# Self-attention's value projection, before the loop over units or inside it

## The chip, the cores and the metric

The kernel runs on one core of one Trainium2 chip. The metric is the device time of one execution in microseconds (us). Unless marked otherwise, times below are from the start of the profiled span.

## The reference

The program is one layer of a perceiver-like network, on `x` of 2 x 256 tokens with 512 features, in float32. Three sublayers follow each other, each added to `x`: a cross-attention to 2 x 4096 context rows, a causal self-attention with linear position biases (ALiBi), and a grouped-query attention with a mixture of 16 experts. Only the second matters here:

```
q, k, v = h @ Wq.T + bq, h @ Wk.T + bk, h @ Wv.T + bv     # h = layernorm(x); 16 heads of 32
scores = q k^T / sqrt(32), masked above the diagonal, + -slope * |i - j|
x = x + (softmax(scores) @ v) @ Wo.T + bo
```

The values `v` enter behind the softmax only; scores need `q` and `k` alone.

## The kernel before

Five blocks run one after the other (queries, cross-attention, self-attention, grouped-query attention, experts). Inside a block each engine has its own instruction stream, written out by hand, and runs it in order; engines meet through semaphores (`wait_ge`, `then_inc`). A block's instructions start when the block before is done on every engine.

The self-attention block is `self_block`, L505 to L739. Its steps:

- The cross-attention's result is turned, divided by its sums and added to `x` (L548 to L556, L654 to L660); layer norm (L557 to L561); PE turns the normed rows and DVE stores them as `hT` (L562 to L565).
- Projections on PE: `q` transposed into banks 4 to 7 and `k` transposed into banks 0 to 3 (L668 to L672), then `v` into banks 4 to 7 (L673 to L677), one bank of 128 x 512 for each of the four row tiles. DVE stores `q` with bias and scale (L567 to L569) and `v` with bias (L570 to L572); ScalarE stores `k` (L614 to L617). PE's `v` number i waits only until bank 4 + i has been read as `q`. Then PE waits for all four `k` and for all four `q` and all four `v` (L678, L679).
- The loop over 16 units, a unit being two heads of one batch row (the list `units`). Each unit goes: scores on PE (`scores`, L681 to L692, banks 0 to 2 in turn for its two heads); bias, mask and maximum on DVE (`bias_and_max`, L574 to L583, into the tile `sa_s`); exponent and sums on ScalarE (`exponent`, L619 to L629); inverse of the sums on DVE (`invert_sums`, L585 to L589); product on POOL (L537 to L541); transposes on PE (`transposes`, L695 to L705, banks 3 and 4 or 5 and 6); the copy from PSUM (`columns`), by ScalarE for every third unit and by DVE for the others. Each two units, `weigh_values` (L707 to L721) multiplies with the values into bank 7, and ScalarE stores the result (`store_heads`).
- PE's order in the loop (L725 to L732): in step n the scores of unit n + 1, the transposes of unit n - 2, and in even steps from 4 on the weighing of a pair. The scores of a unit wait for the bias of the first head of the unit before (`biased_done`), as they write its bank again. DVE's order (L598 to L604): in step n the copy of unit n - 3, bias and maximum of unit n, inverse of unit n - 1.
- The output projection (L733 to L739) and its addition to `x` on DVE.

The block's own SyncE stream only starts loads of the next block's weights. The tile `sa_s` lies where `hT` lies (`hT` is no longer read once the loop starts); the products `sa_p` lie in the space of the cross-attention's sums `acc`.

Of the kernel before, what the change touches and what calls it, by code (L numbers as in the profile page):

```python
# [13 lines left out]
F32 = mybir.dt.float32  # L14
F16 = mybir.dt.float16
U32 = mybir.dt.uint32
ALU = mybir.AluOpType
# [3 lines left out]
P = 128  # L21
B = 2
S = 256
E = 512
TOK = B * S
QT = TOK // P
EC = E // P
# [477 lines left out]
def self_block(nc, d, m, ps, r, loaded, prefetch):  # L505
# [3 lines left out]
    xnT_in_psum, hT_ready, proj_in_psum = sem("sa_xnT_in_psum"), sem("sa_hT_ready"), sem("sa_proj_in_psum")  # L509
    qv_ready, k_ready, scores_done, biased_done = sem("sa_qv_ready"), sem("sa_k_ready"), sem("sa_scores_done"), sem("sa_biased_done")  # L510
# [5 lines left out]
    HC = P // AD  # L516
    units = [(b, hp) for b in range(B) for hp in range(AH // 2)]
    N = len(units)
    W = S + P
    on_act = lambda n: n % 3 == 2  # L520
    by_act = lambda n: sum(on_act(k) for k in range(n + 1))
# [2 lines left out]
    with nc.Block(no_gpsimd_drain=True) as block:  # L524
# [18 lines left out]
        @block.vector  # L543
        def _(dve):
            own = Steps(vec_step)
            for i in range(QT):

                dve.wait_ge(att_in_psum, i + 1)  # L548
                heads = ps[:, 2 * i:2 * i + 2, :].rearrange("p a (h w) -> p (a h) w", w=32)
                own.mark(dve.reciprocal(r.recip[:, :], heads[:, :, XD]))  # L550
                own.wait(dve)
                own.mark(dve.tensor_tensor(r.att[:, :].rearrange("p (h k) -> p h k", h=XH), heads[:, :, 0:XD],
                                           spread(r.recip[:, :], 2, XD), ALU.mult))
                own.wait(dve)
                own.mark(dve.tensor_tensor(m.x[:, i, :], m.x[:, i, :], r.att[:, :], ALU.add))
                own.wait(dve)  # L556
            norm_stats_vector(dve, m, m.x, own, stats_ready)  # L557
            dve.wait_ge(rstd_ready, 1)
            for i in range(QT):
                dve.tensor_scalar(r.xn[:, i, :], m.x[:, i, :], m.mv[:, i, 0:1], m.rstd[:, i:i + 1],  # L560
                                  ALU.subtract, ALU.mult).then_inc(xn_ready, 1)  # L561
            for i in range(QT):  # L562
                dve.wait_ge(xnT_in_psum, i + 1)
                dve.tensor_copy(r.hT[:, :, i * P:(i + 1) * P],
                                ps[:, i, :].rearrange("p (c t) -> p c t", c=EC)).then_inc(hT_ready, 1)  # L565
            dve.wait_ge(loaded, 16 * m.n_self_loads)
            for o in range(EC):  # L567
                dve.wait_ge(proj_in_psum, o + 1)
                dve.tensor_scalar(r.qT[:, o, :], ps[:, 4 + o, :], r.bq[:, o:o + 1], AD ** -0.5, ALU.add, ALU.mult).then_inc(qv_ready, 1)  # L569
            for o in range(EC):  # L570
                dve.wait_ge(proj_in_psum, 2 * EC + o + 1)
                dve.tensor_tensor(r.v[:, o, :], ps[:, 4 + o, :], r.bv[:, :], ALU.add).then_inc(qv_ready, 1)  # L572

            def bias_and_max(n):  # L574
                dve.wait_ge(scores_done, n + 1)
                if n >= 2:
                    dve.wait_ge(exp_done, n - 1)
                for e in range(2):
                    dve.scalar_tensor_tensor(r.s[:, n % 2, e, :], r.rel[:, :], -slopes[2 * units[n][1] + e], ps[:, (2 * n + e) % 3, 0:W],
                                             ALU.mult, ALU.add).then_inc(biased_done, 1)  # L580
                dve.wait_ge(biased_done, 2 * n + 2)
                dve.tensor_reduce(r.negmax[:, n % 2, 0:2], r.s[:, n % 2, :, 0:S], AX.X, ALU.max, negate=True)
                dve.tensor_reduce(r.negmax[:, n % 2, 2:4], r.s[:, n % 2, :, S:W], AX.X, ALU.max, negate=True).then_inc(max_done, 1)  # L583

            def invert_sums(n):  # L585
                dve.wait_ge(exp_done, n + 1)
                if n >= 2:
                    dve.wait_ge(probs_ready, n - 1)
                dve.reciprocal(r.recips[:, n % 2, :], r.sums[:, n % 2, :]).then_inc(recip_ready, 1)  # L589

            def columns(n):
                dve.wait_ge(pT_in_psum, n + 1)
                if n >= 4:
                    dve.wait_ge(av_done, n // 2 - 1)
                bank = 3 + 2 * (n % 2)
                dve.tensor_copy(r.pT[:, n % 4, :], ps[:, bank:bank + 2, :].rearrange("p a b -> p (a b)")[:, 0:2 * W]).then_inc(pT_ready, 1)

            for n in range(N + 3):  # L598
                if valid(n - 3) and not on_act(n - 3):
                    columns(n - 3)  # L600
                if valid(n):
                    bias_and_max(n)
                if valid(n - 1):
                    invert_sums(n - 1)  # L604
            for i in range(QT):
                dve.wait_ge(out_in_psum, i + 1)
                dve.tensor_tensor(r.att[:, :], ps[:, i % 2, :], r.bo[:, :], ALU.add).then_inc(out_read, 1)
                dve.wait_ge(out_read, i + 1)
                own.mark(dve.tensor_tensor(m.x[:, i, :], m.x[:, i, :], r.att[:, :], ALU.add))
                own.wait(dve)  # L610
# [42 lines left out]
        def _(pe):  # L653
            for i in range(QT):  # L654
                b, t = i // (S // P), i % (S // P)
                for half in range(2):
                    for g in range(GROUPS):
                        at = (B * half + b) * 2 * E + g * S + t * P
                        last = pe.transpose(ps[:, 2 * i + half, g * P:(g + 1) * P], m.acc[:, at:at + P], m.ident[:, :])
# [8 lines left out]
            for w, bank0 in ((r.wq, 4), (r.wk, 0)):  # L668
                for o in range(EC):
                    for c in range(EC):  # L670
                        last = pe.matmul(ps[:, bank0 + o, :], w[:, c, o * P:(o + 1) * P], r.hT[:, c, :], start=c == 0, stop=c == EC - 1)
                    last.then_inc(proj_in_psum, 1)  # L672
            for i in range(QT):  # L673
                pe.wait_ge(qv_ready, i + 1)
                for c in range(EC):
                    last = pe.matmul(ps[:, 4 + i, :], r.hT[:, c, i * P:(i + 1) * P], r.wv[:, c, :], start=c == 0, stop=c == EC - 1)
                last.then_inc(proj_in_psum, 1)  # L677
            pe.wait_ge(k_ready, EC)  # L678
            pe.wait_ge(qv_ready, 2 * EC)  # L679

            def scores(n):  # L681
                b, hp = units[n]
# [12 lines left out]
            def transposes(n):  # L695
                pe.wait_ge(probs_ready, n + 1)
                if n >= 2:
                    if on_act(n - 2):
                        pe.wait_ge(pT_by_act, by_act(n - 2))
                    else:  # L700
                        pe.wait_ge(pT_ready, n - 1 - by_act(n - 2))

                for k, (e, at) in enumerate(((0, S), (0, 0), (1, S), (1, 0), (0, P), (1, P))):
                    last = pe.transpose(ps[:, 3 + 2 * (n % 2) + k // 4, (k % 4) * P:(k % 4 + 1) * P], r.p[:, n % 3, e, at:at + P], m.ident[:, :])
                last.then_inc(pT_in_psum, 1)  # L705

            def weigh_values(q):  # L707
                b, c = units[2 * q][0], units[2 * q][1] // 2
                pe.wait_ge(pT_ready, 2 * q + 2 - by_act(2 * q + 1))
                if by_act(2 * q + 1):  # L710
                    pe.wait_ge(pT_by_act, by_act(2 * q + 1))
                if q >= 1:
                    pe.wait_ge(oT_ready, q)
                for k in range(HC):
                    rows, h, pT = slice(AD * k, AD * (k + 1)), HC * c + k, r.pT[:, (2 * q + k // 2) % 4, :]
                    pe.matmul(ps[rows, 7, 0:S], r.v[:, 2 * b, h * AD:(h + 1) * AD], pT[:, (k % 2) * S:(k % 2 + 1) * S],
                              start=True, stop=False, tile_position=(0, AD * k), skip_group_check=True)
                for k in range(HC):
                    rows, h, pT = slice(AD * k, AD * (k + 1)), HC * c + k, r.pT[:, (2 * q + k // 2) % 4, :]
                    last = pe.matmul(ps[rows, 7, P:S], r.v[:, 2 * b + 1, h * AD:(h + 1) * AD], pT[:, 2 * S + (k % 2) * P:2 * S + (k % 2 + 1) * P],  # L720
                                     start=False, stop=True, tile_position=(0, AD * k), skip_group_check=True)  # L721
                last.then_inc(av_done, 1)
# [3 lines left out]
            for n in range(N + 3):  # L726
                if valid(n + 1):
                    scores(n + 1)
                if valid(n - 2):
                    transposes(n - 2)  # L730
                if n >= 4 and n % 2 == 0:
                    weigh_values(n // 2 - 2)  # L732
            pe.wait_ge(oT_ready, N // 2)  # L733
# [703 lines left out]
def build(nc, d):  # L1437
# [18 lines left out]
    a = Arena(nc, keep.end)  # L1456
# [48 lines left out]
    s.att = a.take("sa_att", [P, E], F32)  # L1505
    s.recip = a.take("sa_recip", [P, XH], F32)
    s.oT = a.take("sa_oT", [P, EC, TOK], F32)
    s.s = Arena(nc, a.end).take("sa_s", [P, 2, 2, S + P], F32)
    s.hT = a.take("sa_hT", [P, EC, TOK], F32)
    s.qT = a.take("sa_qT", [P, EC, TOK], F32)  # L1510
    s.kT = a.take("sa_kT", [P, EC, TOK], F32)
    s.v = a.take("sa_v", [P, QT, E], F32)
    s.p = Arena(nc, keep.end).take("sa_p", [P, 3, 2, S + P], F32)
    assert keep.end + 3 * 2 * (S + P) * 4 <= acc_end
    s.pT = a.take("sa_pT", [P, 4, 2 * (S + P)], F32)
    s.negmax = a.take("sa_negmax", [P, 2, 4], F32)
    s.sums = a.take("sa_sums", [P, 2, 4], F32)
# [182 lines left out]
```

## Time and profile before

| | us |
|---|---|
| median of 3 runs | 1650.7 (1650.6 to 1663.2) |
| the profiled execution's own time | 1655.0 |
| its span | 1653.2 |

| busy | share of the span |
|---|---|
| PE (TensorE matmul) | 92% |
| ACT (ScalarE) | 63% |
| DVE (VectorE) | 62% |
| PEld (TensorE weight load, beside PE) | 54% |
| POOL (GpSimd) | 42% |

The self-attention block takes about 840 to 988 us of the span. Busy shares are means over stages with different limits; matmuls are pipelined and their ends are modelled, so a busy PE is not PE at its peak. A float32 matmul shows as two in the trace, so 16 matmuls of a projection are counted as 32. PEclk is the TensorE clock that was granted, as a share of its higher level (1.00 is 2.4 GHz, 0.50 is 1.2 GHz). A releaser behind `<-` is what ended the idle time before an instruction.

### The profile page before, as it was taken

The numbers are of one execution on the slowest core, as the hardware profiler recorded it, in microseconds if no ns is written. First come the engines' busy times: TensorE is split into PE (matmuls) and PEld (weight loads), VectorE is DVE, ScalarE is ACT, GpSimd is POOL, SyncE is SP. The second block draws the span as 40 slices with busy tenths as digits, with TensorE's granted clock in tenths as the row PEclk, the third lists the DMA queues.
The fourth block names the chain that finished last, engine by engine and source line by source line (L and its number), as shares of the span: only waits on it lengthen the run. The fifth ranks groups of instructions, "written<-read, shape, count | busy, mean of one in ns | idle before, by whom it ended". The sixth has DMA issues, their size and how long they took to land. (4 is left out here: it accounts for less than half of the span.)

```text
span 1653.2 us, 36665 instructions
## 1 busy us (share of the span) xinstructions
PE 1521.7 (92%) x14882; PEld 885.2 (54%) x14882; DVE 1025.4 (62%) x1792; ACT 1042.3 (63%) x1624; POOL 698.9 (42%) x313
## 2 busy tenths in 40 slices
PE   4899999999999999999969878989998789999996
PEld 2455555555555555555434534544443777888875
DVE  5655555555555555555542644358830799999895
ACT  3688888888888888888821521248931455665553
POOL 1455555555555555555500312320001244567775
PEclk8999999999999999999989578999999699999998
DMA  3111111113211111111040001000011488989995
GB/s 127 52 46 46 42 45 46 46 45 140 73 46 46 41 44 46 46 46 40 8 166 0 1 20 82 0 1 1 1 52 43 178 289 310 335 298 315 320 312 151
DMA packets 35878, 163.28 MB, mean 99 GB/s; under 512 B 4480, under 2 KB 4864, under 8 KB 26368
## 3 DMA queue, kind: packets, MB, share of 16 engines
q1 hardware_dynamic: 26928, 105.63, 18.4%
q0 software_dynamic: 8784, 55.32, 11.0%
q8 instruction: 119, 1.95, 0.5%
q14 instruction: 47, 0.39, 0.1%
HBM read 151.49 MB, written 9.44 MB: 97 GB/s over the span
## 5 line engine op out<-in xcount | busy, mean ns | idle before, releaser
L359 POOL TENSOR_TENSOR krstd<-kvar,neg_half 128x16 f32<-128x16 f32 x128 | 417.9, 3265 | 392.8 <-DVE kvar L374 392.8
L338 ACT ACTIVATE probs<-ps 128x1024 f32<-128x1024 f32 x512 | 495.8, 1025 | 123.9 <-PE ps L467 123.9
L482 PE MATMUL ps<-probs,v 128*17 128x256 f32 x4096 | 245.7, 380 | 0.0
L441 PE MATMUL ps<-w_hi,ctx_hi 128*128 128x512 f16 x512 | 195.3, 381 | 5.3 <-DVE ctx_lo L365 2.8
L443 PE MATMUL ps<-w_hi,ctx_lo 128*128 128x512 f16 x512 | 194.0, 379 | 0.0
L442 PE MATMUL ps<-w_lo,ctx_hi 128*128 128x512 f16 x512 | 194.0, 379 | 0.0
L1380 PE MATMUL ps<-mo_blockT,mo_w_hi 128*128 128x128 f16 x992 | 169.6, 220 | 1.6 <-ACT mo_blockT L1148 1.1
L1381 PE MATMUL ps<-mo_blockT,mo_w_hi 128*128 128x128 f16 x992 | 169.6, 220 | 0.0
L1382 PE MATMUL ps<-mo_blockT,mo_w_lo 128*128 128x128 f16 x992 | 169.6, 220 | 0.0
L1208 DVE SCALAR_TENSOR_TENSOR mo_w_lo<-mo_w_raw,mo_w_hi 128x2048 f16<-128x2048 f32 x62 | 150.1, 2421 | 21.2 <-ACT mo_w_hi L1142 21.1
L482 PEld LDWEIGHTS ps<-probs,v 128*17 128x17 f32 x4096 | 107.4, 97 | 103.3 <-DVE v L385 25.1
L467 PE MATMUL ps<-q,kT 64*128 64x256 f16 x2048 | 157.3, 272 | 4.9 <-ACT probs L338 4.7
L370 DVE TENSOR_REDUCE kss<-ksq 128x16 f32<-128x256 f32 x128 | 53.7, 419 | 163.1 <-ACT ksq L325 163.1
L1142 ACT ACTIVATE mo_w_hi<-mo_w_raw 128x2048 f16<-128x2048 f32 x62 | 118.1, 1905 | 53.7 <-DMA mo_w_raw<-in_experts,mo_w_row 52.8
L380 DVE TENSOR_SCALAR kraw<-ps 128x256 f32<-128x256 f32 x128 | 54.4, 425 | 148.9 <-PE ps L443 148.9
L1075 POOL TENSOR_SCALAR mo_w_hi<-mo_w_raw 128x2048 f16<-128x2048 f32 x31 | 82.3, 2655 | 127.6 <-DMA mo_w_raw<-in_experts 99.8
L467 PEld LDWEIGHTS ps<-q,kT 64*128 64x128 f16 x2048 | 78.4, 94 | 79.9 <-issue 53.4
L1380 PEld LDWEIGHTS ps<-mo_blockT,mo_w_hi 128*128 128x128 f16 x992 | 97.6, 98 | 2.2 <-ACT mo_blockT L1148 1.4
L1382 PEld LDWEIGHTS ps<-mo_blockT,mo_w_lo 128*128 128x128 f16 x992 | 97.7, 98 | 0.0
L1381 PEld LDWEIGHTS ps<-mo_blockT,mo_w_hi 128*128 128x128 f16 x992 | 97.6, 98 | 0.0
L441 PEld LDWEIGHTS ps<-w_hi,ctx_hi 128*128 128x128 f16 x512 | 49.8, 97 | 78.1 <-issue 29.8
L365 DVE SCALAR_TENSOR_TENSOR ctx_lo<-ctx_raw,ctx_hi 128x512 f16<-128x512 f32 x128 | 90.4, 707 | 1.8 <-ACT ctx_hi L319 1.8
(246 smaller groups left out, 2758.9 us busy)
## 6 DMA issues: line engine op xcount, KB each, us to landing
ctx_raw<-in_ctx SPq DMA_DIRECT2D x128, 256.0 KB, 2.6
mo_w_raw<-in_experts SPq DMA_DIRECT2D x16, 2048.0 KB, 8.5
mo_w_raw<-in_experts SPq DMA_DIRECT2D x16, 1024.0 KB, 8.3
ga_wq<-in_ffn_wq SPq DMA_DIRECT2D x1, 4096.0 KB, 16.2
ga_wo<-in_ffn_wo SPq DMA_DIRECT2D x1, 4096.0 KB, 12.5
wkv_raw<-in_xattn_wkv SPq DMA_DIRECT2D x1, 2048.0 KB, 11.6
out<-x SPq DMA_DIRECT2D x5, 256.0 KB, 6.5
x<-in_x SPq DMA_DIRECT2D x1, 1024.0 KB, 5.2
```

What stands on the lines that cost most here:

```text
L338: act.activation(r.probs[:, (n % 2) * GROUPS + g, :], score_ps[g % 2].rearrange("p a b -> p (a b)"), ACT.Exp, scale=XD ** -0.5).then_inc(e ...
L359: pool.tensor_tensor(r.krstd[:, :], r.kvar[:, :], m.neg_half[:, 0:SH], ALU.pow).then_inc(krstd_done, 1)
L441: pe.matmul(kv_ps, x_hi, r.w_hi[:, at], start=c == 0, stop=False)
L442: pe.matmul(kv_ps, x_hi, r.w_lo[:, at], start=False, stop=False)
L443: last = pe.matmul(kv_ps, x_lo, r.w_hi[:, at], start=False, stop=c == EC - 1)
L467: last = pe.matmul(score_ps[g % 2][:, e, k * S:(k + 1) * S], r.kT[rows, n % KTRING, pair * P:(pair + 1) * P], r.q[rows, at:at + S], start= ...
L482: last = pe.matmul(acc[g // 2][32 * k:32 * k + VW, (g % 2) * S:(g % 2 + 1) * S], r.v[:, n % VRING, g * GH + k, :], r.probs[:, (n % 2) * GR ...
L1142: act.activation(r.w13_hi[v % 2][:, at], r.w13_raw[v % 2][:, at], ACT.Copy, scale=W_SCALE).then_inc(hi13_done, 1)
L1208: dve.scalar_tensor_tensor(r.w13_lo[v % 2][:, at], r.w13_raw[v % 2][:, at], W_SCALE, r.w13_hi[v % 2][:, at], ALU.mult, ALU.subtract).then_ ...
L1380: pe.matmul(out, w_hi, x_hi[:, c * P:(c + 1) * P], start=c == 0, stop=False)
L1381: pe.matmul(out, w_hi, x_lo[:, c * P:(c + 1) * P], start=False, stop=False)
L1382: last = pe.matmul(out, w_lo, x_hi[:, c * P:(c + 1) * P], start=False, stop=c == EC - 1)
```

## The change

The value projection leaves its place ahead of the loop. Its four groups of four matmuls become a function `values(i)`, called in the first four steps of PE's loop, behind that step's scores and transposes; the stores become `store_values(i)` in DVE's loop, one step later, behind the inverse of the sums. Since the loop's banks are in use by then, the groups write banks 7, 5, 7 and 7. Groups 2 and 3 wait for stores 1 and 2; `weigh_values` waits for all four stores. The wait ahead of the loop asks for the four `q` only. As `hT` is now read in the loop, `sa_s` moves to the space behind `sa_p`.

```diff
+    V_BANK = [7, 5, 7, 7]
...
-            for o in range(EC):
-                dve.wait_ge(proj_in_psum, 2 * EC + o + 1)
-                dve.tensor_tensor(r.v[:, o, :], ps[:, 4 + o, :], r.bv[:, :], ALU.add).then_inc(qv_ready, 1)
+
+            def store_values(i):
+                dve.wait_ge(proj_in_psum, 2 * EC + i + 1)
+                dve.tensor_tensor(r.v[:, i, :], ps[:, V_BANK[i], :], r.bv[:, :], ALU.add).then_inc(qv_ready, 1)
...
                 if valid(n - 1):
                     invert_sums(n - 1)
+                if 0 <= n - 1 < QT:
+                    store_values(n - 1)
...
-            for i in range(QT):
-                pe.wait_ge(qv_ready, i + 1)
+            def values(i):
+                pe.wait_ge(qv_ready, EC + (i if i >= 2 else 0))
                 for c in range(EC):
-                    last = pe.matmul(ps[:, 4 + i, :], r.hT[:, c, i * P:(i + 1) * P], r.wv[:, c, :], start=c == 0, stop=c == EC - 1)
+                    last = pe.matmul(ps[:, V_BANK[i], :], r.hT[:, c, i * P:(i + 1) * P], r.wv[:, c, :], start=c == 0, stop=c == EC - 1)
                 last.then_inc(proj_in_psum, 1)
             pe.wait_ge(k_ready, EC)
-            pe.wait_ge(qv_ready, 2 * EC)
+            pe.wait_ge(qv_ready, EC)
...
             def weigh_values(q):
                 b, c = units[2 * q][0], units[2 * q][1] // 2
+                pe.wait_ge(qv_ready, EC + QT)
...
                     scores(n + 1)
                 if valid(n - 2):
                     transposes(n - 2)
+                if 0 <= n < QT:
+                    values(n)
...
-    s.s = Arena(nc, a.end).take("sa_s", [P, 2, 2, S + P], F32)
...
-    assert keep.end + 3 * 2 * (S + P) * 4 <= acc_end
+    s.s = Arena(nc, keep.end + 3 * 2 * (S + P) * 4).take("sa_s", [P, 2, 2, S + P], F32)
+    assert keep.end + 5 * 2 * (S + P) * 4 <= acc_end
```

## Rows read from the trace of the kernel before

**Rows 1.** The page: engines' busy time (share of span), and granted clock in 40 slices.

```profile
PE 1521.7 (92%) x14882; PEld 885.2 (54%) x14882; DVE 1025.4 (62%) x1792; ACT 1042.3 (63%) x1624; POOL 698.9 (42%) x313
...
PEclk8999999999999999999989578999999699999998
```

**Rows 2.** Windows: length, then PE, PEld, DVE, ACT, POOL busy; PEclk, DMA share, GB/s.

```profile
840.00:859.00 19.00, 7.36 (x48) 6.75 (x48) 15.12 (x29) 0.00 (x0) 1.20 (x2) 0.73 0.88 359
859.00:873.00 14.00, 13.89 (x33) 6.24 (x34) 2.31 (x4) 0.00 (x0) 0.00 (x0) 1.00 0.01 2
873.00:886.00 13.00, 13.00 (x32) 5.83 (x31) 0.75 (x1) 2.06 (x3) 0.00 (x0) 1.00 0.00 0
886.00:901.00 15.00, 14.57 (x34) 6.09 (x33) 2.46 (x4) 0.69 (x1) 0.00 (x0) 1.00 0.00 0
901.00:911.00 10.00, 7.00 (x38) 5.17 (x38) 7.07 (x16) 5.59 (x24) 3.23 (x4) 0.62 0.00 0
911.00:920.00 9.00, 6.57 (x32) 4.85 (x36) 7.12 (x16) 3.81 (x17) 3.23 (x4) 0.50 0.01 3
...
930.00:940.00 10.00, 9.41 (x54) 6.42 (x52) 5.79 (x14) 6.56 (x26) 4.84 (x6) 0.50 0.00 0
...
950.00:960.00 10.00, 8.93 (x74) 6.06 (x74) 7.66 (x18) 6.01 (x24) 4.82 (x6) 0.77 0.00 1
```

**Rows 3.** Timeline, all engines, 886 to 902: start, us, engine, line, operation [idle before <-releaser].

```profile
886.68 13.90 PE L676 MATMUL ps<-sa_wv,sa_hT 128*128 128x512 f32 x32
...
886.88 0.69 ACT L617 ACTIVATE sa_kT<-ps,sa_bk 128x512 f32<-128x512 f32 x1 [2.75 <-PE ps L671]
...
900.61 0.69 DVE L572 TENSOR_TENSOR sa_v<-ps,sa_bv 128x512 f32<-128x512 f32 x1 [2.74 <-PE ps L676]
...
901.45 0.92 PE L691 MATMUL ps<-sa_kT,sa_qT 32*128 32x256 f32 x8 [0.88 <-DVE sa_v L572]
```

**Rows 4.** Timeline of PE, 902 to 926: scores L691, transposes L704, weighing L716.

```profile
903.02 1.31 PE L691 MATMUL ps<-sa_kT,sa_qT 32*128 32x256 f32 x8 [0.65 <-DVE sa_s L579]
904.99 1.65 PE L691 MATMUL ps<-sa_kT,sa_qT 32*128 32x256 f32 x8 [0.66 <-DVE sa_s L579]
...
908.88 1.54 PE L704 MATMUL ps<-ident,sa_p 128*128 128x128 f32 x6
911.92 1.65 PE L691 MATMUL ps<-sa_kT,sa_qT 32*128 32x256 f32 x8 [1.51 <-DVE sa_s L579]
...
916.56 1.65 PE L691 MATMUL ps<-sa_kT,sa_qT 32*128 32x256 f32 x8 [1.51 <-DVE sa_s L579]
918.14 1.54 PE L704 MATMUL ps<-ident,sa_p 128*128 128x128 f32 x6
919.61 1.04 PE L716 MATMUL ps<-sa_pT,sa_v 128*32 128x256 f32 x8
...
920.80 0.92 PE L691 MATMUL ps<-sa_kT,sa_qT 32*128 32x256 f32 x8
921.65 0.88 PE L704 MATMUL ps<-ident,sa_p 128*128 128x128 f32 x6
924.04 1.65 PE L691 MATMUL ps<-sa_kT,sa_qT 32*128 32x256 f32 x8 [1.51 <-DVE sa_s L579]
```

**Rows 5.** Timeline of DVE: the copy of unit 0 and the bias of unit 3.

```profile
910.45 0.96 DVE L596 COPY sa_pT<-ps 128x768 f32<-128x768 f32 x1 [1.62 <-PE ps L704]
911.33 1.01 DVE L579 SCALAR_TENSOR_TENSOR sa_s<-sa_rel,ps 128x384 f32<-128x384 f32 x2
```

**Rows 6.** Timelines of PE and DVE, 958 to 990: weighing, output projection, next block's first instruction.

```profile
958.90 0.64 PE L716 MATMUL ps<-sa_pT,sa_v 128*32 128x256 f32 x8
959.33 0.43 PE L720 MATMUL ps<-sa_pT,sa_v 128*32 128x128 f32 x8
...
970.34 16.34 PE L738 MATMUL ps<-sa_wo,sa_oT 128*128 128x512 f32 x32 [0.50 <-ACT sa_oT L642]
...
988.81 0.69 DVE L105 BATCH_NORM_STATS2 bn<-x 128x6 f32<-128x512 f32 x1 [0.60 <-PEq L524]
```

## The prediction

> **What bounds the kernel now.** I read the page's busy shares first: PE is busy 92% of the span and every other engine 63% or less [rows 1]. That makes PE the bound on average, but says nothing about one stage. So I read the windows of the self-attention block next [rows 2]. There PE's share changes by stage: in the projections (859 to 901) it is busy all the time at a granted clock of 1.00, the higher of its two levels, 2.4 GHz; in the first units (901 to 920) it is busy 6.6 to 7.0 us of each 9 to 10, at a mean of 0.62 and then 0.50, which is 1.2 GHz. No DMA runs in any of this: the share of the queues is 0.88 in 840 to 859 and at most 0.01 after that. The block therefore isn't bound by loads, and what sets its end is the chain PE to DVE to PE.
>
> The timeline of PE shows that chain. Call the scores of unit n s(n), its transposes t(n), a weighing of values w(q). From the start of s(0) at 901.45 [rows 3] to the start of s(6) at 920.80 [rows 4] are 19.35 us. In it PE stands idle before s(1) to s(5): 0.65, 0.66, 0.66, 1.51 and 1.51 us (the row of s(3) repeats that of s(2)), each until DVE's bias, L579 [rows 4]; 4.99 us. The other 14.36 us are work, most of it at the low clock: a set of scores takes 1.65 us there against 0.92 at 920.80, six transposes 1.54 against 0.88 [rows 4]. The 1.51 us are a column copy of DVE (0.96 us, the bias starts 0.88 after it) and the first half of the bias [rows 5]: s(4) needs the bias of unit 3, which stands behind the copy of t(0) in DVE's queue.
>
> Before the loop stands the value projection, 13.90 us of PE, from 886.68 [rows 3]. The first scores don't need it. They wait for it through the order of PE's queue and through the last value store, which ends at 900.61 + 0.69 = 901.30; 0.15 us later s(0) starts [rows 3].
>
> **The change part by part.**
>
> *Removed from the head.* s(0) now needs all q and k stored. The last k store ends at 886.88 + 0.69 = 887.57 [rows 3]; with the same 0.15 us s(0) starts at 887.72 rather than 901.45: 13.73 us earlier.
>
> *Added on PE.* Four groups of value matmuls, v(0) to v(3), a quarter of 13.90 us or 3.48 us each at the high clock. The order on PE becomes s0 s1 v0 s2 v1 s3 t0 v2 s4 t1 v3 s5 t2 w0 s6. Where do they find idle time? s(2) needed the bias 0.66 us after s(1), v0 is longer; s(3) and v1 likewise. s(4) needed copy and bias, 0.88 + 0.59 us after t(0), v2 is longer; s(5) and v3 likewise. So four of the five idles go, 0.66 + 0.66 + 1.51 + 1.51 = 4.34 us, and 0.65 before s(1) stays. The rest of 13.90 is on the path.
>
> *The clock of that stretch.* With v0 to v3 in it, PE works without a gap from s(1) to t(3). At the high clock the same work costs: six sets of scores at 0.85 (start to start, 920.80 to 921.65 [rows 4]), three sets of transposes at 0.88, w0 at 0.86 (958.90 to 959.33 + 0.43 [rows 6]), together 8.60 where it was 14.36. Stretch from s(0) to s(6): 0.65 + 8.60 + 13.90 = 23.15 us, which is 3.80 longer than 19.35. Net gain 13.73 - 3.80 = 9.93 us.
>
> *The dip.* Two idles stand at the head of both versions (0.9 before s(0), 0.65 before s(1)). A mean of 0.62 in 901 to 911 between the levels 1.00 and 0.50 means that the clock fell after 2.4 us, at 903.4 [rows 2]; it was back around 920.4, where PE had worked without idle from 916.56, 3.9 us [rows 4]. If it falls there again, some 4 us run at half speed, which costs 2.0 us: gain 7.9. In the new order v0 follows s(1) at once, where before another 0.66 us idle followed, so it may not fall. I take 9.0, the middle of 7.9 and 9.9.
>
> *Added on DVE.* Four value stores of 0.69 us [rows 3]. Before, all but the last ran beside PE. Now store i stands in the queue behind the sums' inverse of unit i, and behind it wait the next bias and maximum (store 0), the column copies of t(0) and t(1) (stores 1 and 2) and the bias of unit 5 (store 3); PE's scores and ScalarE's exponents wait for those. It waits for v(i). But what stands behind it needs s(i+2), or t(i-1) after that, and PE issues both after v(i): scores take 0.85 us, the store is done in 0.69. Cost 0, covered by the scores of the next unit; without that cover 4 x 0.69 = 2.8 us.
>
> *Added waits.* v2 and v3 wait for stores 1 and 2, as they write a bank again (7) or precede the first write of bank 5 by t(1). Between lie s(3) and t(0), or s(4) and t(1), 1.73 us against 0.69: 0. w(q) waits for all four stores: 1.73 us of s(5) and t(2) lie between; 0. If a wait itself cost PE as much as the 0.15 us from store to scores, the ten would come to 1.5 us; t(2) to w(0), with two waits between, shows no idle [rows 4], so 0 and 1.5 as the other end.
>
> *Moved:* the tile of biased scores to another place, with the same instructions: 0, neither gain nor loss, as each keeps its shape. The value steps issue no DMA; POOL's and SP's queues hold nothing of them.
>
> *After s(6).* The order is the old one, bound by the same ping-pong, up to the output projection at 970.34 [rows 6]. The block's 7 loads have landed by 859 [rows 2], and the next block starts only when this one ends (988.81, idle before it until PE's queue [rows 6]), so the gain passes on whole. What can differ is the clock of the remaining 49.5 us: bounds 0 and, if the part that ran at the low level ran at the high one, an estimated 12 us: seven scores by 0.73, eight transposes by 0.66, six weighings by 0.33 (1.19 from 919.61 to the next start [rows 4] against 0.86). I take 0: PE's idles of 1.51 us in the ping-pong stay, and with them the clock fell at 924 (s(7) takes 1.65 us again [rows 4]).
>
> **Sum.** 13.73 - 3.80 - 0.9 (half the dip) = 9.0 us. The profiled execution took 1655.0 us (span 1653.2), so 1646.0; it stands 4.3 above the median of the runs, 1650.7, and on the median's footing I forecast 1641.7.
>
> **The rivals.**
>
> *A. The clock falls and stays low through the value groups* (slower). Its place is s(0) to s(6). For it: the loop of before ran at 0.50 even where PE was busy 9.41 of 10 us, 930 to 940 [rows 2]. All at half speed the stretch is 0.65 + 14.36 + 27.8 = 42.8 us, 23.5 longer, and 23.5 - 13.7 = 9.7 us are lost: 1660.4. It decides once more than 9.93 us' worth of the 22.5 us of work, 44%, runs at 1.2 GHz. Against it: the q, k and value matmuls, full 128x128 tiles, hold 1.00 for 42 us [rows 2], and a loop with four such groups is more like them than like 32-row scores. Chance 5%. Of such a case the Trainium skill (TensorE: Matmul & The Clock Gate, section "A second HAM failure mode: psum-queue depth-cycling") says that a PE which idles briefly and often between groups of matmuls swings between its two clocks; by that rule the value groups, moved from an unbroken run into a loop with idles, would run partly cold. Rows 4 agree for the loop of before; no row shows it with the groups in it.
>
> *B. Only the idle is filled.* The scores and transposes stay at 1.2 GHz and the value groups run at 2.4: 0.65 + 14.36 + 13.90 = 28.91, gain 13.73 - 9.56 = 4.2 us: 1646.5. For it: 32-row scores and gaps are what held 0.50. Against: the gaps are gone. 15%.
>
> *C. The clock also stays up behind s(6)*, part of the 12 us above: gain 12 to 21, 1630 to 1639. For it: at 950 to 960 the clock was at 0.77 with the same work [rows 2]. 15%.
>
> *D. No change:* s(0) waits for something else than the values, or the loss comes back in a later block. The waits of s(0) are q and k alone, and both are done by 887.57 [rows 3]; later blocks run on their own loads. 3%, 1650.7.
>
> The forecast itself: 62%, with gains of 6 to 12, 1639 to 1645.
>
> **How the numbers follow.** From no change a measurement of this kernel tells about 1%, 16.5 us. Faster by that needs the upper half of C: 5%. Slower by that needs more than all of A: 2%. The rest, 93%, within. The range takes in the forecast, B and most of C, with 1.5 us for waits and for the spread of the runs: 1634 to 1648.
>
> **What would show it.** Right: s(0) at about 888 and s(6) at 911 to 913; a clock of 0.9 or more between them; value groups of 3.5 us with no idle around them; value stores that are ended by PE and are waited for by nobody; the output projection about 9 us earlier, and the same distance in every later block. Wrong, if value groups take near 7 us (A), scores 1.65 us beside groups of 3.5 (B), if PE idles until a value store (DVE's cover gone), or if the time from s(6) to the output projection leaves 49.5 by more than 3 us (C, or a loss not foreseen).

## The result, and the profile after

The changed kernel takes 0.9943 of the time of the kernel before (95% interval 0.9924 to 0.9963), from 19 runs of each: medians 1647.3 us (1640.7 to 1657.3) and 1658.4 us (1650.6 to 1667.4). 0.0057 of 1658.4 is 9.4 us, with the interval 6.1 to 12.6. The ratio is that of the means, which lie 9.4 us apart; the medians lie 11.1 apart. The forecast was 9.0 us less. It said beside that, with 93%, that a measurement would not tell this from no change; it does. And the level was 5.6 us off, 1641.7 against 1647.3: the 1650.7 that it started from was the median of three runs, two of which lie at the low end of the 19.

The page of the changed kernel, the lines that answer [rows 1] (the profiled execution took 1646.3 us):

```profile
span 1644.5 us, 36673 instructions
...
PE 1518.8 (92%) x14882; PEld 881.3 (54%) x14882; DVE 1023.7 (62%) x1792; ACT 1042.6 (63%) x1624; POOL 700.7 (43%) x313
...
PEclk9899999999999999999989788999999799999998
```

PE's share is the same 92%. A gain of half a per cent doesn't show in these shares; it shows in the stage. The windows by stage (columns as in [rows 2]; other times of start, as each execution has its own):

```profile
862.00:893.00 31.00, 30.03 (x64) 12.99 (x64) 3.65 (x5) 2.29 (x4) 0.00 (x0) 0.91 0.01 3
893.50:916.70 23.20, 22.54 (x116) 12.14 (x116) 16.40 (x33) 10.01 (x41) 6.45 (x8) 1.00 0.00 1
916.70:922.00 5.30, 3.79 (x40) 2.91 (x40) 3.95 (x10) 2.95 (x13) 2.07 (x3) 1.00 0.00 0
922.00:949.00 27.00, 23.51 (x144) 15.94 (x136) 17.07 (x36) 14.65 (x60) 10.83 (x14) 0.50 0.00 1
```

The second line is the stretch from s(0) to s(6): PE is busy for 22.54 of 23.20 us at a granted clock of 1.00, where the kernel before had 0.62 and 0.50 in [rows 2]. After s(6) the old picture is back: from 922 the clock is 0.50.

PE's timeline of the stretch (L695 scores, L680 value groups, L708 transposes, L721 weighing):

```profile
893.51 0.92 PE L695 MATMUL ps<-sa_kT,sa_qT 32*128 32x256 f32 x8 [0.78 <-ACT sa_kT L621]
895.09 0.92 PE L695 MATMUL ps<-sa_kT,sa_qT 32*128 32x256 f32 x8 [0.66 <-DVE sa_s L581]
895.94 3.70 PE L680 MATMUL ps<-sa_wv,sa_hT 128*128 128x512 f32 x8
899.57 0.92 PE L695 MATMUL ps<-sa_kT,sa_qT 32*128 32x256 f32 x8
...
904.90 0.88 PE L708 MATMUL ps<-ident,sa_p 128*128 128x128 f32 x6
905.62 3.60 PE L680 MATMUL ps<-sa_wv,sa_hT 128*128 128x512 f32 x8
909.15 0.92 PE L695 MATMUL ps<-sa_kT,sa_qT 32*128 32x256 f32 x8
...
916.68 0.92 PE L695 MATMUL ps<-sa_kT,sa_qT 32*128 32x256 f32 x8
...
923.16 1.65 PE L695 MATMUL ps<-sa_kT,sa_qT 32*128 32x256 f32 x8 [0.40 <-DVE sa_s L581]
...
964.86 14.72 PE L745 MATMUL ps<-sa_wo,sa_oT 128*128 128x512 f32 x32 [0.49 <-ACT sa_oT L646]
```

Of the five idles of [rows 4] one is left, 0.66 us ahead of s(1). The first scores wait for the last `k` (0.78 us) and no longer for a value store. Scores and transposes have their short durations, 0.92 and 0.88. On DVE:

```profile
899.68 0.69 DVE L574 TENSOR_TENSOR sa_v<-ps,sa_bv 128x512 f32<-128x512 f32 x1 [1.03 <-PE ps L680]
900.54 1.02 DVE L581 SCALAR_TENSOR_TENSOR sa_s<-sa_rel,ps 128x384 f32<-128x384 f32 x2 [0.17 <-PE ps L695]
```

The store waits 1.03 us for its value group, and the bias behind it then waits 0.17 us for its scores: it is the scores that release the bias, not the store.

The stage is best compared over a stretch that owes nothing to the blocks around it: from the end of the last `k` store to the first matmul of the output projection, called M below (the expectations say "the measure"). Its parts in the first two profiles and in a second one of each kernel:

| us | last k store to s(0) | s(0) to s(6) | s(6) to output projection | M |
|---|---|---|---|---|
| before | 13.88 | 19.35 | 49.54 | 82.8 |
| before, again | 13.88 | 19.40 | 45.18 | 78.5 |
| changed | 0.05 | 23.17 | 48.18 | 71.4 |
| changed, again | 0.05 | 23.17 | 47.34 | 70.6 |

The means of M differ by 9.6 us and the runs by 9.4; as the two M of the kernel before lie 4.3 apart, an agreement that close is luck. What repeats is the part up to s(6): 33.23 and 33.28 us before, 23.22 in both profiles of the change, 10.0 less. The spans of the two first profiles differ by 8.7: M gives 11.4 and the stages behind it 3.2, of which the output projection, outside M, is 1.6 (16.34 us in [rows 6], 14.72 above); before it the changed execution lost 5.9, 3.6 of it ahead of the block and 2.3 in the first projections, where its clock came up later (0.91 in the first window above, 1.00 in [rows 2]).

### The profile page after: what moved, and what is told of

Same layout as the page of the kernel before. It is cut to its first block and busy times, and to the rows that moved or that the text cites. A ratio compares the mean times of both kernels' runs of the same rounds, so it can differ in the third digit from the quotient of the medians.

```text
span 1644.5 us, 36673 instructions
## 1 busy us (share of the span) xinstructions
PE 1518.8 (92%) x14882; PEld 881.3 (54%) x14882; DVE 1023.7 (62%) x1792; ACT 1042.6 (63%) x1624; POOL 700.7 (43%) x313
## 3 DMA queue, kind: packets, MB, share of 16 engines
q0 software_dynamic: 8784, 55.32, 11.1%
## 6 DMA issues: line engine op xcount, KB each, us to landing
ga_wq<-in_ffn_wq SPq DMA_DIRECT2D x1, 4096.0 KB, 16.2
```

## The experiments

The theory: the value matmuls cost 13.8 us ahead of the loop and only 3.8 inside, since there they fill PE's idle and scores and transposes run at the high clock. The rivals: that the wait for the last store was the cost; that only idle is filled; that the clock was luck. Each ratio is to the kernel before, with its 95% interval; each M is from one profiled execution.

**Only the wait goes** (label waits_only). The value groups stay ahead of the loop.

```diff
-            pe.wait_ge(qv_ready, 2 * EC)
+            pe.wait_ge(qv_ready, EC)
...
             def weigh_values(q):
                 b, c = units[2 * q][0], units[2 * q][1] // 2
+                pe.wait_ge(qv_ready, 2 * EC)
```

> The value projection stays ahead of the loop; only the wait goes: the first scores wait for q and k, and the weighing waits for the values. Measure: from the end of the last k store to the first matmul of the output projection, 82.8 us before and 71.5 after the change. Theory (it is the place of the 13.9 us of matmuls in PE's queue): only the 0.88 us of idle ahead of the first scores goes, 82 us, ratio to before 0.999 to 1.000. Rival (it is the wait for the last value store that cost): 72 us, ratio 0.994.

Ratio 0.9998 (0.9967 to 1.0029). s(0) starts 12.94 us after the last k store, 0.94 earlier, M is 79.5. It isn't the wait.

**Half of the groups ahead, the last two in the loop** (two_ahead).

```diff
-    V_BANK = [7, 5, 7, 7]
+    V_BANK = [4, 5, 7, 7]
+    AHEAD = 2
...
+            for i in range(AHEAD):
+                values(i)
...
-                if 0 <= n < QT:
+                if AHEAD <= n < QT:
                     values(n)
```

> Groups 0 and 1 stay ahead of the loop, 2 and 3 run in it behind the transposes of units 0 and 1, as in the change. Theory (idle filled and clock held): 6.9 us of head, then idles of 0.65, 0.66 and 0.66, work 8.6 and 7.0 at the high clock, up to 2.5 more if the clock falls at those three idles as it did before; with 48 to 49.5 behind s(6): 72.6 to 76.5 us on the measure (82.8 before, 71.5 changed). Rival (only idle is filled, scores and transposes stay at 1.2 GHz): 79.7 us.

Ratio 0.9966 (0.9950 to 0.9981), M 72.9. s(0) to s(6) took 20.98 us, more than the 17.6 to 20.1 that the expectation's terms add up to: as the scores still ran at 1.00 there, they ended earlier and the idles ahead of s(2) and s(3) were 1.05 and 1.18 us, not 0.66; then the clock fell.

```profile
903.91 0.92 PE L701 MATMUL ps<-sa_kT,sa_qT 32*128 32x256 f32 x8 [1.05 <-DVE sa_s L585]
906.02 1.65 PE L701 MATMUL ps<-sa_kT,sa_qT 32*128 32x256 f32 x8 [1.18 <-DVE sa_s L585]
907.60 1.54 PE L714 MATMUL ps<-ident,sa_p 128*128 128x128 f32 x6
908.93 4.95 PE L684 MATMUL ps<-sa_wv,sa_hT 128*128 128x512 f32 x8
913.81 0.92 PE L701 MATMUL ps<-sa_kT,sa_qT 32*128 32x256 f32 x8
```

Here one sees the clock come back within a value group: it takes 4.95 us instead of 3.6, and the scores behind it 0.92.

**The other half in the loop** (two_in_loop). Groups 2 and 3 ahead, 0 and 1 behind s(1) and s(2).

```diff
+    AHEAD, GROUP = 2, [2, 3, 0, 1]
...
+                if 0 <= n < QT - AHEAD:
+                    values(n + AHEAD)
```

> Groups 2 and 3 stay ahead, 0 and 1 run in the loop behind s(1) and s(2). They fill only two idles of 0.66 us and leave the two of 1.51. Theory: 6.9 + 3.7 idle + 8.6 + 7.0 = 26.2 to s(6), up to 2.5 more once the clock falls at the idles of 1.51 us; 74.4 to 78.2 us on the measure, so 1.7 more than with groups 2 and 3 in the loop. Rival (only idle filled, low clock): 81.4.

Ratio 0.9971 (0.9954 to 0.9989), M 76.2, s(0) to s(6) 22.21, a little above the 19.3 to 21.8 of the expectation's terms and 1.23 more than with the last two in the loop, as the idles of 1.51 ahead of s(4) and s(5) are back. By runs alone the two halves can't be told apart; the stretch, one execution of each, has them in the order expected.

**The changed kernel again** (after_again), without an edit.

> The changed kernel once more, for its clock in a second profile. Theory: s(0) to s(6) again 23.2 us at the high clock (25 if the clock falls for some 4 us at the two idles at the head), 71 to 74 us on the measure, ratio 0.994. Rival (the first profile was lucky with its clock, in general the scores and transposes beside the value groups run at 1.2 GHz): s(0) to s(6) 27 us or more.

Ratio 0.9936 (0.9913 to 0.9960), the stretch again 23.17 us, at 1.00. The high clock of the first profile came again.

**More work in the loop** (more_full). The kernel before, and in its loop four more groups whose results are not used (`sa_s` moved as in the change).

```diff
+            def more(i):
+                for c in range(EC):
+                    pe.matmul(ps[:, V_BANK[i], :], r.hT[0:128, c, i * P:(i + 1) * P], r.wv[0:128, c, :], start=c == 0, stop=c == EC - 1)
...
+                if 0 <= n < QT:
+                    more(n)
```

> The kernel before, with the value projection still ahead of the loop, and four more groups of the same matmuls in the loop where the change puts them; their results are not used. PE does 13.9 us more. Theory (they fill 4.3 us of idle and the clock stays at 2.4 GHz, which saves 5.8): s(0) to s(6) 23.2 us instead of 19.4, 85 to 87 us on the measure (from the last k store's end to the output projection; before 82.8), ratio to before 1.002. Rival (only idle filled): s(0) to s(6) 28.9, 92 us, ratio 1.006. Rival (clock falls with the groups in the loop): 43 us, 106 us, ratio 1.014.

Ratio 1.0037 (1.0008 to 1.0066), M 85.3, s(0) to s(6) 23.16 us. This is the price of the groups in the loop, measured by itself: 13.9 us of matmuls lengthen the stretch by 3.8.

**The same with 32 rows** (more_thin): `0:32` in place of `0:128`; the results are again not used.

> As the run with four more groups, but each of these matmuls uses 32 rows of the array instead of 128 (one quarter of the sum); as many columns, so the same time at the same clock. Results not used. If PE without idle is enough to hold the clock: as with full groups, 85 to 87 us on the measure. If full tiles are what holds it: the stretch falls to 1.2 GHz soon after s(1) and the groups take near 7 us each, s(0) to s(6) 35 to 43 us, 98 to 106 us, ratio 1.009 to 1.014.

Ratio 1.0098 (1.0061 to 1.0135), M 95.0, under the 98 to 106 expected. The two windows, full groups first (from s(0) to s(6)), then thin ones:

```profile
907.70:931.00 23.30, 22.60 (x116) 12.28 (x116) 13.71 (x29) 10.08 (x41) 6.45 (x8) 1.00 0.00 1
```

```profile
911.00:939.00 28.00, 28.00 (x83) 13.93 (x81) 10.19 (x22) 6.40 (x25) 5.20 (x7) 0.50 0.00 1
```

With thin groups PE shows 28.00 of 28.00 us busy, and the clock stays at 0.50; s(0) to s(6) takes 36.1 us (903.04 to 939.14), within the 35 to 43 expected. So the loss of rival A exists with thin groups, and with the full tiles of the value projection it doesn't come. That no idle is left is not enough.

**Value groups ahead of the transposes** (values_first).

```diff
                 if valid(n + 1):
                     scores(n + 1)
+                if 0 <= n < QT:
+                    values(n)
                 if valid(n - 2):
                     transposes(n - 2)
-                if 0 <= n < QT:
-                    values(n)
```

> The changed kernel with each value group ahead of the step's transposes instead of behind them. Groups 2 and 3 then end before t(0) and t(1), so DVE's copy and half bias, 1.51 us, are idle on PE again before s(4) and s(5). Theory: s(0) to s(6) 23.2 + 3.0 = 26.2 us, 74.5 us on the measure (up to 2.5 more if the clock falls). Rival (the place inside a step is of no account, as PE has its 23 us of work anyway): 23.2 and 71.5.

Ratio 0.9983 (0.9957 to 1.0009). The stretch takes 28.26 us, 5.1 more, where 3.0 were expected:

```profile
904.46 0.82 PE L708 MATMUL ps<-ident,sa_p 128*128 128x128 f32 x6
906.79 0.92 PE L695 MATMUL ps<-sa_kT,sa_qT 32*128 32x256 f32 x8 [1.51 <-DVE sa_s L581]
908.96 3.70 PE L680 MATMUL ps<-sa_wv,sa_hT 128*128 128x512 f32 x8 [1.25 <-DVE sa_v L574]
...
917.00 0.64 PE L721 MATMUL ps<-sa_pT,sa_v 128*32 128x256 f32 x8 [0.45 <-DVE sa_v L574]
```

The two idles of 1.51 are back, as expected (the second is the row of s(5), like that of s(4)). Another 1.7 us, 1.25 and 0.45, are waits for value stores; the 0.4 left are not traced. The forecast had these waits covered by a set of scores and one of transposes on PE, 1.73 us between two groups. Both still lie between groups 2 and 3 here, t(0) and s(4), and PE waits all the same: t(0) now comes after group 2, so DVE's copy of it starts only then, and bias, maximum, inverse and store 2 stand behind that copy in DVE's queue. In the change DVE does all but the store while PE works on the group, and DVE is idle for 0.42 us when store 2 comes:

```profile
909.25 0.69 DVE L574 TENSOR_TENSOR sa_v<-ps,sa_bv 128x512 f32<-128x512 f32 x1 [0.42 <-PE ps L680]
```

M is 72.6 all the same, as in this execution the clock stayed up until about 934: from 918 to 934 PE was busy for 10.97 of 16.00 us, and its clock was 1.00. So the place inside a step costs 5 us in the stretch; how much of it the whole kernel keeps, the interval leaves open.

**Half groups** (halves). 256 columns each; those of the second batch row are spread over steps 5 to 11.

```diff
+    HALVES = [(0, 0), (1, 0), (0, 1), (1, 1), (2, 0), (3, 0), (2, 1), (3, 1)]
+    V_STEP = [0, 1, 2, 3, 5, 7, 9, 11]
...
+                row, half = HALVES[i]
                 for c in range(EC):
-                    last = pe.matmul(ps[:, V_BANK[i], :], r.hT[:, c, i * P:(i + 1) * P], r.wv[:, c, :], start=c == 0, stop=c == EC - 1)
+                    last = pe.matmul(ps[:, V_BANK[i], 0:H], r.hT[:, c, row * P:(row + 1) * P], r.wv[:, c, half * H:(half + 1) * H],
+                                     start=c == 0, stop=c == EC - 1)
...
-                if 0 <= n < QT:
-                    values(n)
+                if n in V_STEP:
+                    values(V_STEP.index(n))
```

> The changed kernel with eight half groups (256 of 512 columns, 1.74 us each at the high clock) instead of four: four in steps 0 to 3 for the first batch row, the others in steps 5, 7, 9 and 11, three of which have an idle of 1.51 us of PE. Theory: s(0) to s(6) falls to 16.2 us if the clock holds (7.0 less), and behind s(6) the four others cost 4 x 1.74 less 3 x 1.51 of idle = 2.4 at the high clock, 9.2 at the low one, where each takes 3.5: 67 to 74 us on the measure (71.5 with whole groups). Rival (spread thin, the groups no longer hold the clock in the first units either): s(0) to s(6) 22 us or more, 79 us.

Ratio 0.9867 (0.9838 to 0.9896), M 58.8: 8 us under the lowest figure expected. The stretch to s(6) took 16.64 us, near the 16.2; the gain not foreseen lies behind it:

```profile
894.60:940.00 45.40, 42.12 (x340) 31.88 (x342) 39.48 (x88) 28.47 (x118) 20.26 (x25) 1.00 0.00 1
940.00:953.40 13.40, 9.14 (x78) 5.70 (x76) 6.00 (x12) 7.09 (x26) 5.53 (x8) 0.75 0.01 1
```

The clock is 1.00 for the 45 us to the last units, where the changed kernel had 0.50 from 922 on. Again (halves_again), beside the variant that follows:

> The half groups once more, beside their variant on the same chip. Theory: 58 to 60 us on the measure, clock at 1.00 to the last units, ratio 0.987. Rival (the first profile was lucky with the clock): 65 us or more.

Ratio 0.9839 (0.9818 to 0.9860), M 59.8. In this execution the clock did fall at the head, as the forecast had feared for the change:

```profile
889.00:893.00 4.00, 4.00 (x16) 2.95 (x14) 3.23 (x8) 2.67 (x11) 0.63 (x1) 0.57 0.00 0
893.00:939.00 46.00, 41.59 (x349) 31.06 (x348) 39.80 (x88) 29.57 (x121) 22.03 (x29) 1.00 0.01 1
```

It lasted under 4 us and made the stretch to s(6) 18.28 us instead of 16.64, 1.6 more.

**A half group near the end** (halves_tail): step 15 in place of step 7.

```diff
-    V_STEP = [0, 1, 2, 3, 5, 7, 9, 11]
+    V_STEP = [0, 1, 2, 3, 5, 9, 11, 15]
```

> Half groups in steps 0, 1, 2, 3, 5, 9, 11 and 15: the one of step 7, which filled no idle, goes to step 15, ahead of t(14), where PE was idle 2.62 us. Theory: 1.7 us less than with step 7, and the last units at the high clock too, 1 to 3 us more: 54 to 57 us on the measure, ratio to before 0.985. Rival (without a group in step 7 the clock falls in the middle of the loop): 60 to 64 us.

Ratio 0.9835 (0.9805 to 0.9864), M 56.2, the clock at 1.00 throughout:

```profile
889.40:906.00 16.60, 15.91 (x114) 12.14 (x114) 14.29 (x33) 8.81 (x38) 6.07 (x8) 1.00 0.00 0
906.00:945.50 39.50, 33.07 (x306) 24.01 (x302) 31.15 (x67) 26.51 (x105) 19.70 (x25) 1.00 0.01 1
```

By M it is 2.6 to 3.6 us better than the half groups; the runs don't tell the two apart. Both beat the kernel before by 1.6%; set beside the change's 0.9943, which was not run beside them, that is about 1% more.

**Whole groups, spread** (whole_late): groups 2 and 3 whole, in steps 5 and 9, all four in bank 7.

```diff
-    V_BANK = [7, 5, 7, 7]
+    V_STEP = [0, 1, 5, 9]
...
-                if 0 <= n < QT:
-                    values(n)
+                if n in V_STEP:
+                    values(V_STEP.index(n))
```

> The changed kernel with groups 2 and 3 whole, but in steps 5 and 9 rather than 2 and 3, at two later idles of 1.51 us. As many idles are filled as in the change. Theory (groups spread over the loop keep the clock up for longer; that, more than the idle, is why half groups gave 58.8 us on the measure, from the last k store's end to the output projection): the clock stays up to about 940, 62 us (71.4 and 70.6 changed, less 9.7 for scores, transposes and weighings that run at the high clock between). Rival (it is the splitting alone that pays, by filled idles): 71 us, low clock from 922 on.

Ratio 0.9917 (0.9897 to 0.9938), M 69.1, near the rival's 71 and far from the theory's 62; but the clock was not low throughout, as the rival had it. It fell at 909, behind the first idle of 1.51 us that was back, ahead of s(4) (908.08), and rose again within group 2, which started at 919.40:

```profile
894.30:909.00 14.70, 12.54 (x63) 6.99 (x64) 9.96 (x20) 5.59 (x24) 3.22 (x4) 1.00 0.00 0
909.00:919.40 10.40, 8.89 (x52) 6.52 (x51) 5.72 (x14) 6.55 (x26) 4.83 (x6) 0.50 0.01 2
919.40:949.00 29.60, 25.35 (x193) 15.65 (x192) 23.39 (x49) 15.80 (x63) 11.27 (x14) 0.95 0.00 1
```

So spreading alone isn't it. That half groups win because they stand in both places, at the early idles and the late ones, fits all these runs; no run tests it by itself.

**The kernel before again** (before_again), without an edit.

> The kernel before once more, for its clock in a second profile. Theory: s(0) to s(6) 19.4 us at a clock of 0.5 to 0.6 (it fell in the head's idles), 79 to 83 us on the measure. Rival (its low clock was chance): s(0) to s(6) below 16 us.

The stretch took 19.40 us, as expected. M is 78.5, a little below: behind s(6) the clock was up more often than in the first profile (0.85 from 936 to 955, against 0.50 from 930 to 950).

## Why the prediction was right or wrong

- **The head**, 13.73 us: measured 13.88 - 0.05 = 13.83. That the place in PE's queue is the cost and not the wait is shown by the run with only the wait gone.
- **The stretch from s(0) to s(6)**, 23.15 us: 23.17 in both profiles of the change. Four idles are filled and the clock is 1.00. The growth of 3.8 us was also measured by itself, with the head kept. The two terms together, 9.93, came out as 10.0.
- **The dip**: the falling of the clock for some 4 us was charged at half of 2.0. Neither profile of the change has it; one of the two of the half groups has, at 1.6 us. The term was about 0.9 too large in these two executions; without it the gain forecast would have been 9.9.
- **Stores and waits on DVE**, 0: right in the change, where no scores and no group wait for a store. The reason given for the waits was not the whole one: with the groups ahead of the transposes the same 1.73 us lie between, and PE waits 1.25 and 0.45 us. What the forecast left out is DVE's own queue ahead of the store; in the change it is done 0.42 us early.
- **The moved tile**, 0: a bias takes 1.01 to 1.02 us in either place.
- **Behind s(6)**, 0: 47.3 and 48.2 us against 45.2 and 49.5 (47.1 with only the wait gone). About right in the mean; single executions lie up to 2.2 us from it, by the clock. The 49.5 that the forecast started from was the longest of them.
- **The rivals.** A (the clock falls) was refuted for full groups and is real for thin ones. B (only idle) was refuted by scores of 0.92 us. C showed only as far as the clock stayed up to 922; with half groups the clock stayed up for nearly the whole loop. The Trainium skill (TensorE: Matmul & The Clock Gate, section "What's actually happening") says that the clock follows how busy PE has been of late. The idles of the kernel before and the fall at them agree; the window with 28.00 of 28.00 us busy at 0.50 does not, if busy is read as the trace counts it, and there the measurement decides.
- **The step that failed is "How the numbers follow".** The chances took 1%, 16.5 us, as what a measurement tells from no change, and so put a gain of 9 us that the sum had worked out term by term under "within 1%", 93%. Nineteen runs of each, spread over 17 us, give an interval of 0.2% to each side, 3.3 us, and 9.4 lies clear of no change. The sum should have been believed as a direction: forecast, B and C, 92% together, all lay on the faster side. The level failed by the same neglect: three runs were taken for the median, while the profiled execution, 1655.0, was nearer to the 1658.4 of nineteen; 1658.4 - 9.0 would have been 1649.4.

## What to carry to other kernels

Work that a loop's first steps don't need can be issued inside the loop at nearly the cost of what it exceeds the idle by: look for the idles of the bounding engine, cut the work to their size and put it where the loop's own chain, not PE, is late. Here such full-tile work on PE paid twice, as the small matmuls around it ran at the higher clock. Judge a change of this size by a stretch of the trace between two fixed events as well as by times: executions of one program lie up to 17 us apart here, more than the change is worth.

## What the runs showed of the hardware that was not expected

- PE can be busy without a break and stay at the low clock: 28 us of 32-row matmuls, scores, transposes and a weighing at 0.50, beside 23 us with 128-row groups at 1.00 (22.60 us busy).
- The reverse is seen too: with the value groups ahead of the transposes PE was busy for 10.97 of 16.00 us (918 to 934) at 1.00, where the kernel before had 9.41 of 10.00 busy at 0.50 [rows 2]. Idle on PE is seen ahead of falls of the clock, but these runs don't show what decides.
- Two executions of one program differ by 4.3 us in M (82.8 and 78.5), all of it behind s(6), where the granted clock differs; the first 33 us of M agree to 0.05 us.
- Idle on PE grows as its clock rises: the wait ahead of s(2) was 0.66 us with s(1) at 1.31 us and 1.05 with s(1) at 0.92, since DVE sets the end of both. A gain at the higher clock must be counted against that, if the idle isn't filled.
